# Eight edge slots over eight stretches, four slots of gathered rows, one-hots in pairs, and the input rows in three goes

### Which function is being tuned?

```python
dst = (1250 * uniform(20000) ** 2.0).astype(int32)     # then sorted: many edges per node at low dst
x0 = layernorm(x)                                      # [1250, 512]
msg = relu(x0[src] + edge_attr)                        # [20000, 512], f32
agg = segment_sum(msg, dst, 1250)
h = x0 + relu((x0 + agg) @ W1 + b1) @ W2 + b2
x = x + batchnorm(h) * gamma + beta
out = x + moe(layernorm(x))                            # 8 experts, top 2
```

### What was edited?

Edge rows get eight slots and gathered rows four. The steps no longer go in order: slot r takes the steps of its own stretch, r * 5 to r * 5 + 4, so that a round of eight steps touches eight stretches of the sorted edges. One-hots are made for two of a step's four products in one instruction, in two sets of buffers. The first step is carried through to its products before the second step's addition. The signal at the end of a step multiplies f16 ones instead of the f32 identity. The input rows come in groups of 2, 4 and 4 tiles instead of 3, 3, 3 and 1; ScalarE scales seven of the ten and VectorE three, after the moments of all. Edge loads 2 and up wait for other things. TensorE runs 14 products that nobody reads ahead of the edge steps (`keep_warm` is only moved up in the text).

```diff
-    RING = 5
+    RING = 8
+    XRING = 4
...
-    GROUPS = [(0, 3), (3, 6), (6, 9), (9, NT)]
+    GROUPS = [(0, 2), (2, 6), (6, NT)]
+    SCALED_DVE = (5, NT - 2, NT - 1)
+    STORES = len(GROUPS) + 1
...
-        ea = at("ea", O_G, [RING, J, D])
-        xg = at("xg", O_G + 40 * KB, [RING, J, D])
+        ea = at("ea", O_RAW, [RING, J, D])
+        xg = at("xg", O_G + 40 * KB, [XRING, J, D])
...
-        onehot = sb("onehot", [P, J, P])
+        onehot = at("onehot", O_G + 72 * KB, [2, J, P])
...
+        def step(i, r):
+            return i + r * ROUNDS
...
-            engine.wait_ge(s_xna, g + 1)
-            engine.wait_ge(s_xnv, b - (g + 1))
+            scaled = sum(c < b for c in SCALED_DVE)
+            engine.wait_ge(s_xna, b - scaled)
+            if scaled:
+                engine.wait_ge(s_xnv, scaled)
...
             AHEAD = 2
             for r in range(RING):
                 if r == AHEAD:
-                    sp.wait_ge(s_xnd, 16 * len(GROUPS))
-                load_edges(r, r)
+                    sp.wait_ge(s_xnv, len(SCALED_DVE))
+                    sp.wait_ge(s_xna, NT - len(SCALED_DVE))
+                elif r == AHEAD + 1:
+                    sp.wait_ge(s_xg[0], 16 * J)
+                load_edges(step(0, r), r)
             with sp.Fori(1, ROUNDS - 1) as i:
                 for r in range(RING):
-                    g = i * RING + r
-                    sp.wait_ge(s_step, g - RING + 1)
-                    load_edges(g, r)
+                    sp.wait_ge(s_step, i * RING - RING + (r + 1))
+                    load_edges(step(i, r), r)
...
+                sp.wait_ge(s_step, NSTEP - RING + (i + 1))
...
-            for g in range(NSTEP):
-                if g >= RING:
-                    pool.wait_ge(s_xgp, (g - RING + 1) * HALVES)
-                if g < NFULL:
-                    gathers(g)
-                else:
-                    gathers(g, TAILP, 1)
+            pool.wait_ge(s_xnd, 16 * STORES)
+            for i in range(ROUNDS):
+                for r in range(RING):
+                    g = step(i, r)
+                    if i * RING + r >= XRING:
+                        pool.wait_ge(s_xgp, (i * RING + r + 1 - XRING) * HALVES)
+                    if g < NFULL:
+                        gathers(g, r)
+                    else:
+                        gathers(g, r, TAILP, 1)
...
-            for g, (a, b) in enumerate(GROUPS):
+            def roots(g):
+                a, b = GROUPS[g]
                 act.wait_ge(s_var, g + 1)
                 act.activation(rstd[:, a:b], mv[:, a:b, 1], ACT.Sqrt).then_inc(s_std, 1)
+            roots(0)
+            for g, (a, b) in enumerate(GROUPS):
                 act.wait_ge(s_shift, g + 1)
-                act.activation(xn[:, a, :], x_sb[:, a, :], ACT.Identity, bias=shift[:, a:a + 1],
-                               scale=rstd[:, a:a + 1]).then_inc(s_xna, 1)
+                for c in range(a, b):
+                    if c not in SCALED_DVE:
+                        act.activation(xn[:, c, :], x_sb[:, c, :], ACT.Identity, bias=shift[:, c:c + 1],
+                                       scale=rstd[:, c:c + 1]).then_inc(s_xna, 1)
+                if g == 1:
+                    roots(2)
                 normed(act, g, b)
                 if b < NT:
                     act.dma_start(xrows(xn_dram, a, b), xn[:, a:b, :]).then_inc(s_xnd, 16)
                 else:
+                    act.dma_start(xrows(xn_dram, a, b - 1), xn[:, a:b - 1, :]).then_inc(s_xnd, 16)
                     act.dma_start(xn_dram[(NT - 1) * P:N, :], xn[0:LASTN, NT - 1, :]).then_inc(s_xnd, 16)
-            act.wait_ge(s_xnd, 16 * len(GROUPS))
+                if g == 0:
+                    roots(1)
...
             act.wait_ge(s_turned, 1)
             to_psum(0, 0, 1)
+            relu(0, 1)
+            to_psum(1, 1, 1)
             with act.Fori(0, ROUNDS - 1) as i:
                 for r in range(RING):
-                    to_psum((r + 1) % RING, i * RING + (r + 1), i + 1 + (r + 1) // RING)
-                    relu(r, i * RING + (r + 1))
-            for r in range(RING):
+                    to_psum((r + 2) % RING, i * RING + (r + 2), i * (RING // XRING) + 1 + (r + 2) // XRING)
+                    relu((r + 1) % RING, i * RING + (r + 2))
...
+            def scaled(g, tiles):
+                dve.wait_ge(s_shift, g + 1)
+                for c in tiles:
+                    dve.tensor_scalar(xn[:, c, :], x_sb[:, c, :], rstd[:, c:c + 1], shift[:, c:c + 1],
+                                      ALU.mult, ALU.add).then_inc(s_xnv, 1)
+            def shift_of(g):
+                dve.wait_ge(s_std, g + 1)
+                shifts(*GROUPS[g]).then_inc(s_shift, 1)
             for g, (a, b) in enumerate(GROUPS):
-                dve.wait_ge(s_xin[g], 16)
+                dve.wait_ge(s_xin[g], 16 if b < NT else 32)
                 for c in range(a, b):
                     moments(c)
+                    if g == 2 and c == a:
+                        shift_of(1)
                 variances(a, b).then_inc(s_var, 1)
-                dve.wait_ge(s_std, g + 1)
-                shifts(a, b).then_inc(s_shift, 1)
-                dve.wait_ge(s_shift, g + 1)
-                for c in range(a + 1, b):
-                    dve.tensor_scalar(xn[:, c, :], x_sb[:, c, :], rstd[:, c:c + 1], shift[:, c:c + 1],
-                                      ALU.mult, ALU.add).then_inc(s_xnv, 1)
+                if g == 0:
+                    shift_of(0)
+            scaled(1, SCALED_DVE[:1])
+            shift_of(2)
+            scaled(2, SCALED_DVE[1:])
...
-                    for j in range(width):
-                        dve.wait_ge(s_seg, u * J - (J - 1) + j)
-                        dve.tensor_tensor(onehot[:, j, :], node[:, bass.ds(k * P, P)],
-                                          dstT[:, bass.ds(g, 1), j].broadcast_to([P, P]), ALU.is_equal
-                                          ).then_inc(s_hot, J // width)
+                    over = dve.snap(free, min_val=HALVES, max_val=(NSTEP * NT + 1) * HALVES)
+                    for h in range(HALVES if width == J else 1):
+                        n = min(HJ, width)
+                        dve.wait_ge(s_seg, over - (HALVES - 1) + (h if width == J else HALVES - 1))
+                        js = slice(h * HJ, h * HJ + n)
+                        dve.tensor_tensor(onehot[:, r % 2, js, :], node[:, bass.ds(k * P, P)].unsqueeze(1).broadcast_to([P, n, P]),
+                                          dstT[:, bass.ds(g, 1), js].rearrange("p g j -> p (g j)").unsqueeze(2)
+                                          .broadcast_to([P, n, P]), ALU.is_equal
+                                          ).then_inc(s_hot, 1 if width == J else HALVES)
                     accumulate(u)
                     dve.reg_mov(behind, k)
                     dve.reg_add(unit, unit, 1)
+                    dve.reg_mov(free, u * HALVES + 2 * HALVES)
             dve.wait_ge(s_agg0, len(GROUPS))
+            dve.wait_ge(s_spanv, 1)
             add(0, 0, 1)
+            segment(0, 0)
             add(1, 1, 1)
-            dve.wait_ge(s_spanv, 1)
             with dve.Fori(0, ROUNDS - 1) as i:
                 for r in range(RING):
-                    segment(i * RING + r)
                     add((r + 2) % RING, i * RING + (r + 2), i + 1 + (r + 2) // RING)
+                    segment(step(i, r + 1) if r + 1 < RING else step(i + 1, 0), (r + 1) % RING)
...
+            keep_warm(14, 2)
...
-                        pe.wait_ge(s_hot, u * J - (J - 1) + j)
-                        pe.matmul(acc, onehot[0:parts, j, :], ea[0:parts, r, j, :], start=(j == 0),
-                                  stop=(j == width - 1)).then_inc(s_seg, J // width)
+                        if j % HJ == 0:
+                            pe.wait_ge(s_hot, u * HALVES - (HALVES - 1) + (j // HJ if width == J else HALVES - 1))
+                        last = pe.matmul(acc, onehot[0:parts, r % 2, j, :], ea[0:parts, r, j, :], start=(j == 0),
+                                         stop=(j == width - 1))
+                        if width < J:
+                            last.then_inc(s_seg, HALVES)
+                        elif j % HJ == HJ - 1:
+                            last.then_inc(s_seg, 1)
                     pe.reg_add(unit, unit, 1)
-                pe.matmul(ps[:, 2, 0:1], ident[:, :], ident[:, 0:1], start=True, stop=True).then_inc(s_step, 1)
+                pe.matmul(ps[0:1, 2, 0:1], ones[:, 0:1], ones[:, 0:1], start=True, stop=True).then_inc(s_step, 1)
...
-                    segment(i * RING + r, r, i * RING + (r + 1))
+                    segment(step(i, r), r, i * RING + (r + 1))
             for r in range(RING):
                 g = NSTEP - RING + r
-                segment(g, r, g + 1, J if g < NFULL else 1)
+                segment(step(ROUNDS - 1, r), r, g + 1, J if g < NFULL else 1)
```

(82 more changed lines are left out.)

### What did one profiled run look like?

One profiled execution on the slowest core, in us unless ns is written; L12 is line 12 of the kernel. 1 busy time (PEld: TensorE's weight loads), 2 busy tenths in 40 slices (PEclk: granted clock), 3 DMA queues, 4 the chain that ended last, 5 costly groups with the idle time before them and its releaser, 6 DMA issues.

```text
span 774.0 us, 11882 instructions
## 1 busy us (share of the span) xinstructions
PE 692.0 (89%) x3331; PEld 538.6 (70%) x3332; DVE 468.6 (61%) x801; ACT 358.5 (46%) x406; POOL 252.9 (33%) x242
## 2 busy tenths in 40 slices
PE   0565899899999899994999999999999999999994
PEld 0432444344444788782897998989989899898993
DVE  7485969778887444768765654536555365554420
ACT  2485867778675341461362543425424254242410
POOL 1577777777730000000402504115042150421301
PEclk9979989999999899985999999999999999999998
DMA  8989999999992013063656734637346373462100
GB/s 293 354 261 403 400 402 405 402 401 404 403 389 103 1 55 107 4 224 109 220 186 215 242 110 168 210 135 243 108 159 219 135 246 109 149 227 81 43 1 34
DMA packets 72592, 161.80 MB, mean 209 GB/s; under 512 B 6361, under 2 KB 39145, under 8 KB 67576
## 3 DMA queue, kind: packets, MB, share of 16 engines
q1 hardware_dynamic: 51808, 98.52, 35.9%
q0 software_dynamic: 17888, 57.63, 20.3%
q10 hardware_dynamic: 2872, 5.37, 2.0%
HBM read 148.63 MB, written 13.51 MB: 209 GB/s over the span
## 4 chain that ended last, share of the span: by engine, by line
PE 68%; POOL 9%; DVE 8%; issue 6%; DMA 4%; ACT 2%; DVEq 2%; ACTq 0%; POOLq 0%
PE ps L1077 18%; PE ps L1081 17%; PE ps L1079 17%; PE ps L1125 11%; POOL xg L357 9%; PE ps L1071 3%; DMA xg<-xn_rows,srcT 2%; DVE stats L642 1%; PE ps L1220 1%; DVEq L729 1%; DVE onehot L734 1%; DVE gu_l L864 1%; DMA x_sb<-in_x_dram 1%; DVE dn_l L864 1%; DMA xn_rows<-xn 1%
## 5 line engine op out<-in xcount | busy, mean ns | idle before, releaser
L1125 PE MATMUL ps<-ea,onehot 128*128 128x512 f32 (+1 forms) x386 | 185.0, 629 | 32.5 <-DVE onehot L734 32.1
L357 POOL DMA_INDIRECT xg<-xn_rows,srcT x157 | 149.9, 955 | 69.6 <-issue 46.6
L1077 PE MATMUL ps<-rT_h,gu_h 128*128 128x352 f32 x512 | 165.3, 323 | 0.5 <-DVE rT_l L949 0.5
L1081 PE MATMUL ps<-rT_h,gu_l 128*128 128x352 f32 x512 | 165.6, 323 | 0.0
L1079 PE MATMUL ps<-rT_l,gu_h 128*128 128x352 f32 x512 | 164.8, 322 | 0.0
L1125 PEld LDWEIGHTS ps<-ea,onehot 128*128 128x128 f32 (+1 forms) x386 | 73.5, 199 | 113.6 <-issue 102.3
L398 POOL DMA_INDIRECT out_dram<-y_sb,target x24 | 25.7, 1072 | 284.2 <-DVE y_sb L966 281.2
L710 DVE TENSOR_TENSOR ea<-ea,ps 128x1024 f32<-128x1024 f32 (+1 forms) x79 | 92.2, 1208 | 25.4 <-ACT ps L461 25.4
L461 ACT COPY ps<-xg 128x1024 f32<-128x1024 f32 (+1 forms) x79 | 77.7, 1005 | 60.7 <-DMA xg<-xn_rows,srcT 31.7
L1077 PEld LDWEIGHTS ps<-rT_h,gu_h 128*128 128x128 f32 x512 | 96.2, 188 | 1.5 <-DVE rT_l L949 1.0
L1081 PEld LDWEIGHTS ps<-rT_h,gu_l 128*128 128x128 f32 x512 | 97.1, 190 | 0.0
(11 more groups left out here) (189 smaller groups left out, 856.8 us busy)
## 6 DMA issues: line engine op xcount, KB each, us to landing
ea<-in_edge_attr_dram SPq DMA_DIRECT2D x39, 1024.0 KB, 8.0
raw<-in_L_ffn_w_gate_dram SPq DMA_DIRECT2D x32, 512.0 KB, 3.8
raw<-in_L_ffn_w_up_dram SPq DMA_DIRECT2D x32, 512.0 KB, 5.4
raw<-in_L_ffn_w_down_dram SPq DMA_DIRECT2D x32, 512.0 KB, 4.3
xg<-xn_rows,srcT POOLq DMA_INDIRECT x157, 8.3
x_sb<-in_x_dram SPq DMA_DIRECT2D x3, 768.0 KB, 6.8
xn_rows<-xn ACTq DMA_DIRECT2D x3, 768.0 KB
out_dram<-x_sb SPq DMA_DIRECT2D x1, 2304.0 KB
```

The costliest lines, as they stand in the source:

```text
L357: pool.indirect_dma_start(xg[0:parts, g % RING, j, :], None, xn_dram[:, :], bass.IndirectOffsetOnAxis(ap=srcT[0:parts, g, j:j + 1], axis=0 ...
L1077: pe.matmul(o, lh, rh, start=first, stop=False, skip_group_check=True)
L1081: ins = pe.matmul(o, ll, rh, start=False, stop=last, skip_group_check=True)
L1125: pe.matmul(acc, onehot[0:parts, j, :], ea[0:parts, r, j, :], start=(j == 0), stop=(j == width - 1)).then_inc(s_seg, J // width)
```

### What were the times without the change?

| what | us |
|---|---|
| median of three runs | 777.25 |
| lowest and highest | 774.57, 777.75 |
| the profiled execution's own time | 776.03 |
| its span | 774.0 |
| last product of the edge steps starts, from the span's start | 251.35 |
| copy to PSUM, addition (each twice a step), relu (once), means | 1.01, 1.21, 1.87 |
| four products of one node tile at full clock | 3.68 |
| TensorE, VectorE, ScalarE, GpSimd busy | 692.0, 468.6, 358.5, 252.9 |

### Did it help?

New time over old: 1.0071, so slower.

The changed kernel takes 781.95 us (median of 20 executions, 777.47 to 787.85) against 776.68 us (20 executions, 774.22 to 779.05) for the kernel before. The ratio is 1.0071, 95% interval 1.005 to 1.0093: slower by 0.7%, where 1.4% faster was forecast.

A forecast was written before the change was run, and what follows sets the result against it. Transfers near 404 GB/s, GpSimd's back-to-back gathers and a trailing TensorE were taken as close to their limits. Gains of 9 + 3 us less about 1 for slot waits made 11 us: 766 us, 8 times in 10 between 759 and 772.5.

The forecast's parts named there:

- The shorter tail: Behind the last full step's gathers: side by side stretches spread TensorE's two-tile steps evenly, about 20 us instead of 30, some 9 us gained.
- Waits for the slots, sized at 1 us: In the edge steps: new waits of GpSimd on four slots of gathered rows take back about 1 us.
- the strongest way to the other side: Four slots hold only 20 us of gathers; GpSimd blocked 0.5 us in each of 40 steps gives 786 us; slower 0.03.
- Gathers 2 to 3 us earlier: At the start: moments first and seven tiles scaled on ScalarE let gathers begin 2 to 3 us earlier than 25.46.
- The dip in the transfers that eight slots would fill: Early edge loads: a full ring waits for the first step, losing 6.9 us; eight slots fill it, adding nothing to the gathers' chain.

### Why was the prediction wrong?

The prediction was a gain of 11 us: 9 from a shorter tail, 3 from an earlier start, less 1 for waits on four slots. The kernel lost 0.7% instead. The profiled execution, one of the slower half, shows a loss of 10.9 us up to the last edge product, which can be split the same way: gathers start 3.2 us later, GpSimd needs 18.4 us more from the first to the last of them, and the tail behind the last one is 10.7 us shorter. This is a split and not yet a cause: in both kernels the chain of waits leaves GpSimd ahead of the end and runs over TensorE and VectorE (from 155.47 us before, from 213.79 after).

**The main cause of the loss** is that the gathers, issued one right behind the other before, are held up at two places. In the middle, the four slots of gathered rows run full: GpSimd waited 20.2 us for a copy to free one, against 0.6 us before. With a fifth slot it waited 3.1 us, and the kernel took 776.84 us (0.9996 of before, where the changed kernel has 1.0071). At the start, the third edge load is issued at 17.14 us, beside the last stores of the normed rows, and the next five at 36.37 us, beside the second step's gathers. With those loads moved behind the stores, as before the change, the kernel took 776.27 us (0.9986). With both put back and all else as changed it took 771.66 us (0.993). So the two together cost 1.4%, which is more than the whole loss, and the rest of the change makes the kernel 0.7% faster. They are not wholly separate: with the loads moved and four slots, GpSimd's waits were down to 13.8 us already.

**The shorter tail** (30 us behind the last gather shrinks to about 20, a gain of 9) held in size. The trace shows 29.6 us before and 18.9 us after. With the two losses out of the way, steps over stretches took 771.66 us and steps in order 780.84 us: 9.2 us. The reason given, that steps of two node tiles crowd the end in sorted order, holds too. After the last gather, TensorE has five full steps and the small one left in either order; in sorted order two of the five touch two tiles, over stretches none does, and 2 x 3.7 us is most of the difference. Two of the five in the timeline of the kernel before, and two of the kernel with both parts put back:

```profile
229.26 7.12 PE L1125 MATMUL ps<-ea,onehot 128*128 128x512 f32 x16
240.45 7.12 PE L1125 MATMUL ps<-ea,onehot 128*128 128x512 f32 x16
```

```profile
224.13 3.69 PE L1172 MATMUL ps<-ea,onehot 128*128 128x512 f32 x8 [0.16 <-DVE onehot L772]
227.85 3.70 PE L1172 MATMUL ps<-ea,onehot 128*128 128x512 f32 x8
```

The sum behind the 20 us was landing 8.3, copies, additions and relu 6, and the products of two tiles, 7.4; these come to 21.7. With both parts put back, the last full step's copies began 8.7 us after its last gather was issued and its relu ended 6.7 us later. But then it waited 2.3 us for TensorE, which was still at earlier steps, and had one tile to multiply, not two. So the tail of 21.3 us has nearly the forecast size with other terms in its last third, and that part is luck.

**Waits for the slots, sized at 1 us**, is the step that was furthest off: they were 20.2 us in the trace. The prediction named the danger itself as the strongest way to the other side, with 20 us of blocked gathers, and gave slower a chance of 3 in 100. It had reckoned the slots against the mean step: issue 5, landing 8 to 11, two copies. What it left out is the run of neighbouring steps. A step of two tiles takes TensorE 7.8 us and GpSimd only 5.0, and the stretches put three such steps in a row once and two in a row twice. Behind the three GpSimd waited 2.24 and 3.10 us, behind the two pairs 12.4 us in all; there gathers had landed late (13.2 and 13.3 us) and the granted clock of the pair's first products was 0.5, so that its first step took 9.9 us and not 7.1. With four slots and the steps in order, where no two such steps are neighbours, GpSimd waited 5.3 us instead of 20.2, yet that kernel took 785.1 us, since its tail was back at 30.4 us. Neighbouring heavy steps are not enough by themselves: with edge loads held to five steps ahead, GpSimd passed the run of three with waits of 0.3 us and waited 8.1 us in all. The stretches shortened the tail and needed the slot that was taken away: the same property, read once for its gain and not for its price.

**Gathers 2 to 3 us earlier** (3 in the sum) missed in sign. The norming did end earlier: the last store was issued at 17.51 us instead of 20.26, which the prediction took for the first of the stores. But it took 10.24 us instead of 4.30, and the gathers began 3.2 us later. The prediction counted the engines' work ahead of the store and not what was on the transfer queues beside it. With the loads behind the stores, the first gather went out at 25.20 us with four slots and at 24.31 us with five, 0.3 and 1.2 us earlier than before the change, and the last store still took 6.75 and 5.34 us. The larger groups may be why: 1,792 KB of stores are issued in the 2.4 us up to the last one, against 768 KB before. No run put the groups back.

**The dip in the transfers that eight slots would fill** moved instead of going. Before, the fifth to seventh slice of 6.1 us lost 6.9 us against 404 GB/s. After, the third and fourth (94 and 239 GB/s) lose (808 - 333) / 404 * 6.1 = 7.2 us, because the fourth edge load now waits for the first gathers to land (SyncE stood 18.9 us for them). Once they had, five edge loads went out together at 36.37 us, and the gathers got the smaller share of the transfers. This is the changed kernel's share by queue from 36 to 60 us (packets, MB, share of the 16 engines' time; q1 has the edge rows, q0 the gathers), and then the gathers' in the same stretch of the kernel before:

```profile
q1 hardware_dynamic: 851, 6.23, 64.8%
q0 software_dynamic: 906, 2.98, 33.9%
```

```profile
q0 software_dynamic: 1577, 5.17, 65.8%
```

Gathers moved 2.98 MB in 24 us, 124 GB/s, while GpSimd issued a quarter of a megabyte every 1.25 us, 210 GB/s. TensorE stood 12.0 us before its second step. The Trainium skill, page "DMA: Bandwidth & Descriptors", section "Queues, rings and completion order", says that each DMA engine takes turns, packet by packet, between the queues that have work. The trace agrees, as far as the packets it counts are those of the rule: the two queues got nearly the same number, 851 and 906, and the one with the larger packets got twice the bytes.

**What stays open.** Holding the edge loads to five steps ahead with nothing else changed gave 781.62 us (1.0032, 1.0 to 1.0064), which is not told from the changed kernel. With both losses out and the steps in order, the kernel is still 0.56% slower than before (1.003 to 1.0083). Its last edge product ended 2.1 us later than before, and the unchanged part behind it took 524.0 us instead of 521.5 in the one trace each. The part behind the last edge product took 519.4 to 524.0 us over the eight traces, so 2.5 us there show nothing. No run separated what of the 0.56% is the eight edge slots, the first step alone, the pairs of one-hots or the f16 signal. Moving the loads behind the stores did two things at once, one load away from the stores and five away from the second step's gathers, and no run did one alone. Why gathers landed 13 us after issue ahead of the two pairs is open, and so is what parts the changed kernel's executions into two groups over 10 us.

### What carries over to other kernels?

Look at the worst run of neighbouring steps when a ring is sized, and not at the mean step alone: sum what the consumer takes over as many steps as the ring holds, and compare it with what the producer needs. How full the ring is when the run comes decides what it costs, 5.3 us behind three heavy steps here and almost nothing with the edge loads held back. When work is reordered to even out an end, look at which heavy steps become neighbours. And a load that is allowed to start earlier should be checked against the transfer that starts the critical chain: here one load beside a store, and five beside the second step's gathers, took back more than the time saved in the norming.

### What did the runs show of the hardware?

With edge loads and gathers both queued, from 36 to 60 us of the changed kernel, packets went about one for one (851 to 906), so that bytes went by packet size: 7.3 KB (6.23 MB / 851) against 3.3 KB (2.98 MB / 906). In the same stretch it was 853 to 914 with a fifth slot alone and 842 to 923 with the steps in order alone, and from 24 to 48 us with the loads moved behind the stores 864 to 842. The queue that was asked for 210 GB/s got 124 while the transfers as a whole ran at 384 GB/s. The last store of the normed rows took 10.24 us in the changed kernel, where an edge load was issued with it, 6.75 us with the loads moved behind the stores, and 5.34 us with a fifth slot besides; 4.30 us in the kernel before, which issues less in the last 2.4 us. After TensorE had stood 4.30 us, its granted clock was 0.51 for the next 5.8 us, which is the lower of its two levels (1.2 of 2.4 GHz), and the products of two node tiles took 9.93 us instead of 7.13.
